# Two wide attentions of a four-layer AdaLN block: a second bank for P V, the key totals in a score bank, and inverse totals spread by DMA

## The chip, the core and the metric

The kernel runs on one core of a Trainium2 chip. Its engines are PE (TensorE, matrix products), DVE (VectorE), ACT (ScalarE), POOL (GpSimd) and SP, which here only issues DMAs. Each works through its own list of instructions in order and waits on semaphores that the others raise. The metric is the device time of one execution in microseconds (us); lower is better.

## The reference

Four AdaLN layers are applied one after another to x of 4 batches x 512 tokens x 128 features: layer norm with a shift and a scale, an attention, a gate, and the same around a feed-forward part. The change touches the attentions of layer 0 and layer 3 alone. Both have 16 heads of 64 features; layer 3 masks causally.

```python
q = (x @ Wq).reshape(b, s, H, DH)
k = (x @ Wk).reshape(b, s, H, DH)
v = (x @ Wv).reshape(b, s, H, DH)
scores = jnp.einsum('bqhd,bkhd->bhqk', q, k) * SCALE
attn = jax.nn.softmax(scores, axis=-1)
out = jnp.einsum('bhqk,bkhd->bqhd', attn, v).reshape(b, s, H * DH)
return out @ Wo + bo
```

## The kernel before

`wide_attention` is called twice, with `causal` False (layer 0, "the full attention") and True (layer 3, "the causal one"). A **head** j is one of 4 batches x 16 heads = 64; a **group** g is a pair of heads, so there are 32. Every engine's program is a loop over **windows** j, one head each, and the order within a window is written out by hand in that engine's `window(j)`. The queries and keys of 512 tokens are cut in Q = 4 chunks of 128.

The scores are computed twice. First with queries on the partitions (`scores`, L624) into two banks `s_ps`, only to take each row's maximum on DVE (`maxima`, L802, into `neg_max`). The four columns of maxima are then turned into rows by a product with the identity (`turn_max`, L634, which writes a corner of bank 1 of `s_ps`), and DVE places them as extra rows in `q_parts_b` (`place_max`, L809). Then with keys on the partitions, and the maximum taken off by those rows (`scores_t`, L640 and L644, into two banks `p_ps`), so that ACT can take the exponential (`exps`, L751, into `probs_t`). In window j, PE works on `scores` of head j, `scores_t` of head j-1, and the product with V of an older group.

For group g the work behind the exponentials is:

- POOL adds the four chunks of `probs_t` (`sum_keys`, into `key_sums` or a part of `h_feat`).
- PE multiplies with V (`times_v`, L655), chunks 0 and 1 in odd window 2g+3, 2 and 3 in even window 2g+4, into the one bank `o_ps`.
- In window 2g+4, PE adds `key_sums` over the partitions (`totals`, L666, 8 products of 128 columns, into the bank `z_ps`); DVE takes the reciprocal (`invert`, L814, 128x128); PE spreads the inverse over the partitions by products with a matrix of zeros and ones (`spread_totals`, L673, 4 products, 8 passes); ACT copies that to SBUF (`copy_totals`, L759); DVE multiplies it with `o_ps` (`normalise`, L821, into `ctx_t`).
- PE projects out (`project_out`, L681) at the end of odd window 2g+5.

At the end of each window stands half of a later group's projection to q or k (`project`, three products L79 to L81), from which ACT and DVE make the split parts (`high_of_q`, `low_of_q`, L791, and the same for k). q, k and score operands are fp32r, which PE takes in one pass; operands in plain fp32 (`turn_max`, `times_v`, `totals`, `spread_totals`, `project_out`) take two passes, and the trace counts two matmuls for each.

SP loads Wq and Wk of a group into one of two slots (L513, L514) once POOL has split the group that was there. The eight PSUM banks are `s_ps` 2, `p_ps` 2, and `qk_ps`, `o_ps`, `z_ps`, `y_ps` one each.

Of the kernel before, what the change touches and what calls it, by code (L numbers as in the profile page):

```python
# [27 lines left out]
P = 128  # L28
# [430 lines left out]
def wide_attention(core, layer, causal, wq, wk, wo, bo):  # L459
# [5 lines left out]
    QR = 5  # L465
    (loaded, x_biased, bo_gated, q_full, k_full, q_high, k_high, q_made, k_made, s_full, neg_max, max_turned, max_placed,
     probs_full, probs, masked, z_step, z_summed, z_full, z_inverse, z_spread, z_copied, o_full, ctx_made, y_full, y_gated, x_added,
     w_high, w_split, cleared) = (signal(core, n) for n in (
         "loaded", "x_biased", "bo_gated", "q_full", "k_full", "q_high", "k_high", "q_made", "k_made", "s_full", "neg_max",
         "max_turned", "max_placed", "probs_full", "probs", "masked", "z_step", "z_summed", "z_full", "z_inverse", "z_spread", "z_copied", "o_full",  # L470
         "ctx_made", "y_full", "y_gated", "x_added", "w_high", "w_split", "b_cleared"))
    wslot = [signal(core, "weights_slot0"), signal(core, "weights_slot1")]
    CLEARS = 9
    Z_STEPS = Q if causal else Q - 1

    with ExitStack() as ctx:
        tmp = lambda name, shape, dt=F32: ctx.enter_context(nc.sbuf_tensor(f"{name}_{layer}", shape, dt))
        psum = lambda name, shape: ctx.enter_context(nc.psum_tensor(f"{name}_{layer}", shape, F32))
        wq_s, wk_s = tmp("wq_slot", [P, 2, P]), tmp("wk_slot", [P, 2, P])
# [8 lines left out]
        nm = tmp("neg_max", [P, 2, Q])  # L488
        tick = tmp("tick", [P, 1])
        ctx_t = tmp("ctx_t", [P, S])  # L490
        yg = core.h[:, 2 * S:3 * S].rearrange("p (q d) -> p q d", q=Q)
        rzb = core.h[:, 2 * S:3 * S]
        more_sums = core.h[:, 0:S], core.h[:, 3 * S:4 * S]
        key_sums = lambda j: zs[:, j % 2, :] if j % 4 < 2 else more_sums[j % 2]
        spread = core.h[:, S:2 * S].rearrange("p (q d) -> p q d", q=Q)
        s_ps, p_ps = psum("s_ps", [P, 2, S]), psum("p_ps", [P, 2, S])
        qk_ps, o_ps, z_ps, y_ps = (psum(n, [P, S]) for n in ("qk_ps", "o_ps", "z_ps", "ya_ps"))
# [8 lines left out]
        turned = s_ps[0:Q, 1, 0:P]  # L506

        with nc.Block() as block:

            @block.sync  # L510
            def _(sp):
                def load(g):
                    sp.dma_start(wq_s[:, g % 2, :], wq[in_batch(g), :, :]).then_inc(wslot[g % 2].sem, 16)  # L513
                    sp.dma_start(wk_s[:, g % 2, :], wk[in_batch(g), :, :]).then_inc(wslot[g % 2].sem, 16)  # L514

                load(0)
                load(1)
                sp.dma_start(wo_sb[:], wo.rearrange("g f n -> f g n")).then_inc(loaded.sem, 16)
                sp.dma_start(bo_sb[:], bo.broadcast_to([P, P])).then_inc(loaded.sem, 16)
                for g in range(2, NG):  # L520
                    sp.wait_ge(*w_split(g - 1))
                    load(g)

            @block.gpsimd
            def _(pool):
                def split(g):
                    s = g % 2
                    pool.wait_ge(*wslot[s](32 * (g // 2) + 32))
                    if g >= 2:
                        pool.wait_ge(*k_full(g - 1))  # L530
                    for m, w in enumerate((wq_s, wk_s)):
                        last = pool.tensor_tensor(w_hi[:, s, m, :], w[:, s, :], core.zeros[:, 0:P], ALU.add)
                    last.then_inc(w_high.sem, 1)
                    pool.wait_ge(*w_high(g + 1))
                    for m, w in enumerate((wq_s, wk_s)):
                        last = pool.tensor_tensor(w_lo[:, s, m, :], w[:, s, :], w_hi[:, s, m, :].bitcast(F32),
                                                  ALU.subtract)
# [35 lines left out]
                pool.memset(spread, 0.0).then_inc(cleared.sem, 1)  # L573
# [2130 lines left out]
```

## Time and profile before

| | |
|---|---|
| time, median of 3 runs | 2638.87 us (2635.08 to 2639.13) |
| the profiled execution: time, span | 2632.71 us, 2630.7 us |
| PE busy over the span | 2164.1 us, 82% |
| DVE, ACT, POOL busy | 1781.1, 1305.8, 1035.3 us |
| reciprocals (L814) | 64, 957 to 959 ns each |
| ACT copies of the spread totals (L759) | 64, 586 to 589 ns each |

The full attention runs its windows from about 100 to 565 us of the span, the causal one from about 1950 to 2393 us. Within each, the pattern repeats every two windows, an even and an odd one ("a pair"). Matmuls are pipelined, and the profile models their ends; so PE's time is read from one start to the next.

### The profile page before, as it was taken

The numbers are of one execution on the slowest core, as the hardware profiler recorded it, in microseconds if no ns is written. First come the engines' busy times: TensorE is split into PE (matmuls) and PEld (weight loads), VectorE is DVE, ScalarE is ACT, GpSimd is POOL, SyncE is SP. The second block draws the span as 40 slices with busy tenths as digits, with TensorE's granted clock in tenths as the row PEclk, the third lists the DMA queues.
The fourth block names the chain that finished last, engine by engine and source line by source line (L and its number), as shares of the span: only waits on it lengthen the run. The fifth ranks groups of instructions, "written<-read, shape, count | busy, mean of one in ns | idle before, by whom it ended". The sixth has DMA issues, their size and how long they took to land. (4 is left out here: it accounts for less than half of the span.)

```text
span 2630.7 us, 38426 instructions
## 1 busy us (share of the span) xinstructions
PE 2164.1 (82%) x11900; PEld 1523.2 (58%) x11900; DVE 1781.1 (68%) x3566; ACT 1305.8 (50%) x2392; POOL 1035.3 (39%) x1853
## 2 busy tenths in 40 slices
PE   6699999995998799999599996489769999996052
PEld 5355555553776488888467774268546666665051
DVE  3476777665998477777499995569746766663333
ACT  3466666653787344444355554345546666653030
POOL 0566565652221433333122210034146666661415
PEclk8799999996999799999699997689879999996586
DMA  3000000001110000000121100034100000000072
GB/s 112 24 9 9 11 9 9 9 1 66 65 56 9 8 5 4 4 4 1 42 69 54 34 17 3 4 120 150 61 21 11 11 11 11 11 4 1 30 210 65
DMA packets 81289, 88.94 MB, mean 34 GB/s; under 512 B 16028, under 2 KB 64727, under 8 KB 80983
## 3 DMA queue, kind: packets, MB, share of 16 engines
q1 hardware_dynamic: 77816, 78.79, 9.6%
q0 software_dynamic: 3328, 8.33, 1.0%
q8 instruction: 77, 1.26, 0.2%
q14 instruction: 68, 0.56, 0.1%
HBM read 75.34 MB, written 11.80 MB: 33 GB/s over the span
## 5 line engine op out<-in xcount | busy, mean ns | idle before, releaser
L751 ACT ACTIVATE probs_t<-p_ps 128x512 f32<-128x512 f32 (+3 forms) x512 | 264.6, 518 | 215.2 <-PE p_ps L644 198.4
L802 DVE TENSOR_REDUCE neg_max<-s_ps 128x1 f32<-128x512 f32 (+3 forms) x512 | 295.7, 578 | 57.2 <-PE s_ps L627 32.1
L1872 DVE TENSOR_TENSOR a_low_e<-weighed_e,a_high_e 128x512 fp32r<-128x512 f32 (+1 forms) x324 | 269.5, 832 | 0.3
L655 PE MATMUL o_ps<-probs_t,v 128*64 128x512 f32 (+3 forms) x1024 | 234.8, 537 | 3.3 <-POOL probs_t L546 2.4
L79 PE MATMUL up_ps<-h_high_e,w_high_e 128*128 128x512 f32 (+1 forms) x520 | 209.6, 403 | 19.4 <-DVE h_low_e L1896 19.2
L1813 ACT CAST a_high_e<-weighed_e 128x512 fp32r<-128x512 f32 (+1 forms) x324 | 199.2, 615 | 51.6 <-DVE weighed_e L1867 50.1
L640 PE MATMUL p_ps<-q_parts,k_parts_a 128*128 128x512 f32 (+3 forms) x512 | 224.3, 438 | 0.5 <-ACT probs_t L751 0.4
L1245 ACT ACTIVATE probs_t<-p_ps 128x512 f32<-128x512 f32 (+3 forms) x256 | 111.3, 437 | 218.9 <-PE p_ps L1109 218.9
L1599 POOL TENSOR_TENSOR w_high_e<-w_slot_e,zeros 128x256 fp32r<-128x256 f32 (+3 forms) x49 | 74.6, 1523 | 365.3 <-PE up_ps L81 213.1
L81 PE MATMUL up_ps<-h_high_e,w_low_e 128*128 128x512 f32 (+1 forms) x520 | 206.8, 398 | 0.0
L80 PE MATMUL up_ps<-h_low_e,w_high_e 128*128 128x512 f32 (+1 forms) x520 | 206.6, 397 | 0.0
L640 PEld LDWEIGHTS p_ps<-q_parts,k_parts_a 128*128 128x128 f32 x512 | 98.5, 192 | 180.2 <-issue 95.2
L644 PE MATMUL p_ps<-q_parts_b,k_parts_b 128*128 128x512 f32 (+3 forms) x512 | 189.2, 369 | 4.2 <-DVE q_parts_b L809 3.7
L624 PE MATMUL s_ps<-k_parts_a,q_parts 128*128 128x512 f32 (+3 forms) x512 | 188.4, 369 | 0.4 <-DVE neg_max L802 0.4
L1131 PE MATMUL o_ps<-v,probs_t 128*128 (+1 forms) x1280 | 184.7, 275 | 0.0
L809 DVE TENSOR_TENSOR q_parts_b<-s_ps,own_tile 4x512 fp32r<-4x512 f32 x128 | 87.0, 680 | 137.2 <-PE s_ps L634 137.0
L1320 DVE TENSOR_REDUCE neg_max<-s_ps 128x1 f32<-128x512 f32 (+3 forms) x256 | 124.8, 488 | 76.5 <-PE s_ps L1092 75.3
L1825 ACT ACTIVATE activated_e<-up_ps,b_slot_e 128x512 f32<-128x512 f32 x196 | 134.7, 687 | 78.0 <-PE up_ps L81 67.0
L744 ACT CAST k_parts_a<-qk_ps 64x512 fp32r<-64x512 f32 x256 | 148.6, 580 | 49.5 <-PE qk_ps L81 43.6
L1131 PEld LDWEIGHTS o_ps<-v,probs_t 128*128 128x128 f32 x1280 | 167.7, 192 | 6.5 <-issue 2.1
L1041 POOL TENSOR_TENSOR tick<-zeros 128x1 f32<-128x1 f32 x256 | 64.0, 250 | 236.3 <-ACT probs_t L1245 236.3
L79 PE MATMUL y_ps<-a_high_e,w_high_e 128*128 128x512 f32 (+1 forms) x324 | 133.1, 411 | 24.1 <-DVE a_low_e L1872 24.0
(317 smaller groups left out, 5407.4 us busy)
## 6 DMA issues: line engine op xcount, KB each, us to landing
g_slot_e<-g_rows SPq DMA_DIRECT2D x66, 512.0 KB, 3.8
wq_slot<-l_wq SPq DMA_DIRECT2D x80, 64.0 KB, 1.8
slots_in<-zeros SPq DMA_DIRECT2D x8, 512.0 KB, 7.4
wk_slot<-l_wk SPq DMA_DIRECT2D x64, 64.0 KB, 2.0
w_slot_e<-l_w SPq DMA_DIRECT2D x16, 256.0 KB, 2.9
se_xb<-slots_in SPq DMA_DIRECT2D x16, 256.0 KB, 3.1
se_w<-l_w SPq DMA_DIRECT2D x16, 256.0 KB, 3.5
slots_out<-se_y POOLq DMA_DIRECT2D x16, 256.0 KB, 3.2
```

Of the source, the lines that this page charges most:

```text
L79: pe.matmul(out, w_hi, a_hi, start=start, stop=False, skip_group_check=True)
L80: pe.matmul(out, w_hi, a_lo, start=False, stop=False, skip_group_check=True)
L81: return pe.matmul(out, w_lo, a_hi, start=False, stop=True, skip_group_check=True)
L624: mm = pe.matmul(s_ps[:, i % 2, 0:keys(i)], q_st[:, j % QR, i * P:(i + 1) * P], k_a[:, j % 4, 0:keys(i)], start=True, stop=True)
L640: pe.matmul(into, k_a[:, j % 4, i * P:(i + 1) * P], q_st[:, j % QR, seen(i)], start=True, stop=False)
L644: pe.matmul(into, k_b[:, j % 4, i * P:(i + 1) * P], q_b[:, j % QR, seen(i)], start=False, stop=True)\
L655: mm = pe.matmul(o_ps[half(h), seen(c)], core.v[:, batch(g) * Q + c, f:f + DV], pt[:, j % 4, c, seen(c)], start=c == 0, stop=c == Q - 1, s ...
L751: act.activation(pt[:, j % 4, i, seen(i)], p_ps[:, i % 2, seen(i)], ACT.Exp).then_inc(probs.sem, 1)
L802: dve.tensor_reduce(nm[:, j % 2, i:i + 1], s_ps[:, i % 2, 0:keys(i)], AX_X, ALU.max, negate=True)\
L1131: mm = pe.matmul(o_ps[:, h % 2, i, 0:PV_COLS], pt[:, h % 2, c, i * P:(i + 1) * P], core.v[:, batch(g) * Q + c, bass.ds((in_batch(g) * hpg ...
L1813: act.copy(a_hi[:, u % 4, :], a_f[:, u % 4, :]).then_inc(a_high.sem, 1)
L1872: dve.tensor_tensor(a_lo[:, u % 4, :], a_f[:, u % 4, :], a_hi[:, u % 4, :].bitcast(F32), ALU.subtract)\
```

## The change

- `o_ps` gets two banks, used by turns (`g % 2`). The bank `z_ps` goes: the totals are written to columns 128 to 255 of bank 1 of `s_ps`, beside the turned maxima in its columns 0 to 127.
- `totals` moves from behind `scores(j, 1)` to directly ahead of `turn_max`, and waits for all maxima of head j-1. `scores(j, 1)`, which writes bank 1 again, waits in even windows for the reciprocal too.
- On DVE, `invert` stands directly behind `place_max`, ahead of the window's first maximum (before: behind it). `normalise` moves from the even window to the following odd one, ahead of its last maximum.
- `spread_totals` on PE and `copy_totals` on ACT go. SP sends each of the 8 rows of `z_inverse` that hold sums by a DMA to 64 partitions of `h_feat` (64 runs of 512 bytes each), and `normalise` waits for the eight.
- `project_out(g)` moves from the end of odd window 2g+5 to the end of even window 2g+6; the loops run one window longer. `add_to_x`, which ends a batch, moves with it to odd windows.
- `neg_max` and a copy of the identity are fp32r, so that `turn_max` is one pass.
- Three slots for Wq and Wk in place of two, since the loads now stand in SP's list between the spreading DMAs. The matrix of zeros and ones is no longer made.

```diff
-        turned = s_ps[0:Q, 1, 0:P]
+        turned, z_ps = s_ps[0:Q, 1, 0:P], s_ps[:, 1, P:2 * P]
...
+                def spread_totals(g):
+                    sp.wait_ge(*z_inverse(g + 1))
+                    if g:
+                        sp.wait_ge(*ctx_made(g))
+                    for c in range(Q):
+                        for h in range(2):
+                            row = 32 * c + 16 * h
+                            sp.dma_start(rzb[half(h), c * P:(c + 1) * P], rz[row:row + 1, :].unsqueeze(1).broadcast_to([1, DV, P]))\
+                              .then_inc(z_spread.sem, 16)
...
-                for g in range(2, NG):
-                    sp.wait_ge(*w_split(g - 1))
-                    load(g)
+                sp.wait_ge(*w_split(1))
+                load(3)
+                for g in range(NG):
+                    if g + 4 < NG:
+                        sp.wait_ge(*w_split(g + 2))
+                        load(g + 4)
+                    spread_totals(g)
...
                 def scores(j, i):
...
                         pe.wait_ge(*max_placed(j))
+                        if j % 2 == 0 and j >= 4:
+                            pe.wait_ge(*z_inverse((j - 4) // 2 + 1))
...
-                    pe.matmul(turned, nm[:, j % 2, :], core.ident[:], start=True, stop=True).then_inc(max_turned.sem, 1)
+                    pe.matmul(turned, nm[:, j % 2, :], ident_r[:], start=True, stop=True).then_inc(max_turned.sem, 1)
...
-                    if c == 0:
-                        pe.wait_ge(*ctx_made(g))
+                    if c == 0 and g >= 2:
+                        pe.wait_ge(*ctx_made(g - 1))
...
                 def totals(g):
...
                     pe.wait_ge(*z_summed(2 * g + 2))
-                    pe.wait_ge(*ctx_made(g))
+                    pe.wait_ge(*z_inverse(g))
+                    pe.wait_ge(*neg_max(min(2 * g + 4, NJ) * Q))
...
-                def spread_totals(g):
-                    pe.wait_ge(*z_inverse(g + 1))
-                    for c in range(Q):
-                        mm = pe.matmul(z_ps[:, c * P:(c + 1) * P], spread[:, c, :], rz[:], start=True, stop=True)
-                    mm.then_inc(z_spread.sem, 1)
...
                 def invert(g):
                     dve.wait_ge(*z_full(g + 1))
-                    dve.reciprocal(rz[:], z_ps[:, 0:P]).then_inc(z_inverse.sem, 1)
+                    if g:
+                        dve.wait_ge(*z_spread(128 * g))
+                    dve.reciprocal(rz[:], z_ps).then_inc(z_inverse.sem, 1)
...
                 def normalise(g):
-                    dve.wait_ge(*z_copied(g + 1))
+                    dve.wait_ge(*z_spread(128 * (g + 1)))
...
-                    dve.tensor_tensor(ctx_t[:], o_ps[:], rzb, ALU.mult).then_inc(ctx_made.sem, 1)
+                    dve.tensor_tensor(ctx_t[:], o_ps[:, g % 2, :], rzb, ALU.mult).then_inc(ctx_made.sem, 1)
```

On PE, this is the first part of an even window of the full attention that has totals (window 4), before. L624 is `scores`, L634 `turn_max`, L655 `times_v`, L640 and L644 `scores_t`, L666 `totals`, L673 `spread_totals`.

```order
L624 MATMUL s_ps<-k_parts_a,q_parts 128x512 [waits neg_max,k_high,q_made]
L634 MATMUL s_ps<-ident,neg_max 4x128 [waits neg_max]
L655 MATMUL o_ps<-probs_t,v 64x512 [waits probs]
...
L644 MATMUL p_ps<-q_parts_b,k_parts_b 128x512 [waits max_placed,k_made]
L624 MATMUL s_ps<-k_parts_a,q_parts 128x512 [waits neg_max,max_placed]
L666 MATMUL z_ps<-key_sums,z_to_rows 32x128 [waits ctx_made,z_summed]
L666 MATMUL z_ps<-key_sums,z_to_rows 32x128 x7
L640 MATMUL p_ps<-q_parts,k_parts_a 128x512 [waits probs]
...
L673 MATMUL z_ps<-z_inverse,h_feat 128x128 [waits z_inverse]
L673 MATMUL z_ps<-z_inverse,h_feat 128x128 x3
```

And the same window after the change, where the lines are L636 for `scores`, L679 for `totals`, L646 for `turn_max`, L667 for `times_v`, L652 and L656 for `scores_t`:

```order
L636 MATMUL s_ps<-k_parts_a,q_parts 128x512 [waits neg_max,k_high,q_made]
L679 MATMUL s_ps<-key_sums,z_to_rows 32x128 [waits neg_max,z_inverse,z_summed]
L679 MATMUL s_ps<-key_sums,z_to_rows 32x128 x7
L646 MATMUL s_ps<-ident_r,neg_max 4x128 [waits neg_max]
L667 MATMUL o_ps<-probs_t,v 64x512 [waits probs]
...
L656 MATMUL p_ps<-q_parts_b,k_parts_b 128x512 [waits max_placed,k_made]
L636 MATMUL s_ps<-k_parts_a,q_parts 128x512 [waits neg_max,z_inverse,max_placed]
```

The totals stand ahead of the turning, the spread is gone, and the second score waits for the reciprocal.

On DVE, an even window of the full attention (window 4) before: L809 places the maxima, L802 takes one, L814 is the reciprocal, L791 makes low parts of q, L821 normalises.

```order
L809 TENSOR_TENSOR q_parts_b<-s_ps,own_tile 4x512 [waits max_turned]
L802 TENSOR_REDUCE neg_max<-s_ps 128x1 [waits s_full]
L814 RECIPROCAL z_inverse<-z_ps 128x128 [waits z_full]
L802 TENSOR_REDUCE neg_max<-s_ps 128x1 [waits s_full]
L791 SCALAR_TENSOR_TENSOR q_parts<-qk_ps,q_parts 64x512 [waits q_high]
...
L821 TENSOR_TENSOR ctx_t<-o_ps,h_feat 128x512 [waits y_full,o_full,z_copied]
L802 TENSOR_REDUCE neg_max<-s_ps 128x1 [waits s_full]
```

After, an even window and the end of the odd one behind it; the lines are L803, L796, L810, L785 (q) and L791 (k), and L817.

```order
L803 TENSOR_TENSOR q_parts_b<-s_ps,own_tile 4x512 [waits max_turned]
L810 RECIPROCAL z_inverse<-s_ps 128x128 [waits z_spread,z_full]
L796 TENSOR_REDUCE neg_max<-s_ps 128x1 [waits s_full] x2
L785 SCALAR_TENSOR_TENSOR q_parts<-qk_ps,q_parts 64x512 [waits q_high]
...
L791 TENSOR_TENSOR k_parts_b<-qk_ps,k_parts_a 64x512 [waits k_high]
L817 TENSOR_TENSOR ctx_t<-o_ps,h_feat 128x512 [waits y_full,o_full,z_spread]
L796 TENSOR_REDUCE neg_max<-s_ps 128x1 [waits s_full]
```

The reciprocal has moved ahead of the first maximum of its window, and the normalising one window on, where it waits for the DMAs (`z_spread`).

## Rows read from the trace of the kernel before

**Rows 1.** Windows of both attentions: us, each engine's busy us (instructions), granted clock.

```profile
160.00:520.00 360.00, 350.07 (x1900) 194.22 (x1902) 254.14 (x379) 229.36 (x397) 216.72 (x231) 1.00 0.03 9
2000.00:2360.00 360.00, 341.55 (x2367) 219.13 (x2368) 248.01 (x430) 224.30 (x449) 234.49 (x578) 1.00 0.04 10
```

**Rows 2.** Waits of PE from 160 to 520 us: total us, times, longest.

```profile
PE s_ps L634 <- DVE neg_max L802: 9.1, 24, 0.4
```

**Rows 3.** Timeline of PE, one pair, full attention: start, us, instruction, [idle <-releaser].

```profile
291.00 0.40 PE L624 MATMUL s_ps<-k_parts_a,q_parts 128*128 128x512 f32 x1
291.32 0.38 PE L634 MATMUL s_ps<-ident,neg_max 128*4 128x128 f32 x2
291.64 1.08 PE L655 MATMUL o_ps<-probs_t,v 128*64 128x512 f32 x4
...
293.22 0.39 PE L624 MATMUL s_ps<-k_parts_a,q_parts 128*128 128x512 f32 x1
293.54 0.64 PE L666 MATMUL z_ps<-h_feat,z_to_rows 128*32 128x128 f32 x16
294.11 0.50 PE L640 MATMUL p_ps<-q_parts,k_parts_a 128*128 128x512 f32 x1
294.45 0.40 PE L644 MATMUL p_ps<-q_parts_b,k_parts_b 128*128 128x512 f32 x1
...
296.35 0.40 PE L644 MATMUL p_ps<-q_parts_b,k_parts_b 128*128 128x512 f32 x1
296.59 1.05 PE L673 MATMUL z_ps<-z_inverse,h_feat 128*128 128x128 f32 x8
...
297.71 0.39 PE L640 MATMUL p_ps<-q_parts,k_parts_a 128*128 128x512 f32 x1
...
298.88 0.39 PE L624 MATMUL s_ps<-k_parts_a,q_parts 128*128 128x512 f32 x1
...
301.30 0.39 PE L644 MATMUL p_ps<-q_parts_b,k_parts_b 128*128 128x512 f32 x1
301.53 0.40 PE L624 MATMUL s_ps<-k_parts_a,q_parts 128*128 128x512 f32 x1
...
306.43 0.40 PE L624 MATMUL s_ps<-k_parts_a,q_parts 128*128 128x512 f32 x1
```

**Rows 4.** Timeline of DVE in the same even window.

```profile
291.75 0.68 DVE L809 TENSOR_TENSOR q_parts_b<-s_ps,own_tile 4x512 fp32r<-4x512 f32 x1 [1.89 <-PE s_ps L634]
...
294.25 0.96 DVE L814 RECIPROCAL z_inverse<-z_ps 128x128 f32<-128x128 f32 x1 [1.23 <-PE z_ps L666]
...
298.30 0.69 DVE L821 TENSOR_TENSOR ctx_t<-o_ps,h_feat 128x512 f32<-128x512 f32 x1 [0.38 <-ACT h_feat L759]
```

**Rows 5.** Timeline of PE, one pair of the causal attention.

```profile
2153.24 0.38 PE L634 MATMUL s_ps<-ident,neg_max 128*4 128x128 f32 x2 [0.22 <-DVE neg_max L802]
...
2159.58 0.38 PE L634 MATMUL s_ps<-ident,neg_max 128*4 128x128 f32 x2
...
2161.13 0.28 PE L624 MATMUL s_ps<-k_parts_a,q_parts 128*128 128x256 f32 x1
...
2165.45 0.50 PE L79 MATMUL qk_ps<-h_high,w_high 128*128 128x512 f32 x1 [0.37 <-DVE q_parts L791]
...
2166.77 0.38 PE L634 MATMUL s_ps<-ident,neg_max 128*4 128x128 f32 x2 [0.23 <-DVE neg_max L802]
```

**Rows 6.** Timeline of SP at the start of the full attention: DMAs issued back to back.

```profile
72.67 0.42 SPq L513 DMA_DIRECT2D wq_slot<-l_wq  x1
73.14 0.43 SPq L514 DMA_DIRECT2D wk_slot<-l_wk  x1
...
74.09 0.58 SPq L519 DMA_DIRECT2D bo_sb<-l_bo  x1
```

**Rows 7.** DMA view, 294 to 300 us: packets, MB, share of 16 engines; us to landing.

```profile
q1 hardware_dynamic: 288, 0.13, 7.6%
...
wk_slot<-l_wk SPq DMA_DIRECT2D x1, 64.0 KB, 1.9
```

More of the change, by code:

```diff
@@ L526, in split @@
                 def split(g):
[L527 to L528 removed]
+                    s, r = g % 2, g % WS
+                    pool.wait_ge(*wslot[r](32 * (g // WS) + 32))
                     if g >= 2:
@@ L654, in times_v @@
                         f = (in_batch(g) * 2 + h) * DV
-                        mm = pe.matmul(o_ps[half(h), seen(c)], core.v[:, batch(g) * Q + c, f:f + DV], pt[:, j % 4, c, seen(c)],
+                        mm = pe.matmul(o_ps[half(h), g % 2, seen(c)], core.v[:, batch(g) * Q + c, f:f + DV], pt[:, j % 4, c, seen(c)],
                                        start=c == 0, stop=c == Q - 1, skip_group_check=True)
@@ L693, in window @@
                         scores(j, 0)
+                    if has_v and chunk:
+                        totals(g)
                     if has_t:
@@ L701, in window @@
                         scores(j, 1)
-                    if has_v and chunk:
-                        totals(g)
                     if has_t:
@@ L711, in window @@
                         scores_t(j - 1, 2)
-                    if has_v and chunk:
-                        spread_totals(g)
                     if j < NJ:
@@ L729, in _ @@
                 pe.wait_ge(*loaded(32))
-                for j in range(NJ + 4):
+                for j in range(NJ + 5):
                     window(j)
@@ L770, in window @@
                     if 1 <= j <= NJ:
-                        for i in range(3):
+                        for i in range(Q):
                             exps(j - 1, i)
-                    if j % 2 == 0 and 4 <= j < 2 * NG + 4:
-                        copy_totals((j - 4) // 2)
-                    if 1 <= j <= NJ:
-                        exps(j - 1, 3)
                 act.wait_ge(*cleared(CLEARS))
@@ L783, in _ @@
                     high_of_k(h, other).then_inc(k_high.sem, 1)
-                for j in range(NJ + 4):
+                for j in range(NJ + 1):
                     window(j)
@@ L834, in window @@
                 def window(j):
-                    t, g = j // 2 + 1, (j - 4) // 2
-                    ends = j % 2 == 0 and 0 <= g < NG
+                    t = j // 2 + 1
                     if 1 <= j <= NJ:
                         place_max(j - 1)
+                    if j % 2 == 0 and 4 <= j < 2 * NG + 4:
+                        invert((j - 4) // 2)
                     for i in range(Q):
-                        if i == 3 and ends:
-                            normalise(g)
+                        if i == 3 and j % 2 and j >= 5:
+                            normalise((j - 5) // 2)
                         if j < NJ:
@@ L845, in window @@
                             (low_of_k if j % 2 else low_of_q)(2 * t + i - 1)
-                        if i == 0 and ends:
-                            invert(g)
-                    if j % 2 == 0 and j >= 6 and ((j - 6) // 2) % G == G - 1:
-                        add_to_x(((j - 6) // 2) // G)
+                    if j % 2 and j >= 7 and ((j - 7) // 2) % G == G - 1:
+                        add_to_x(((j - 7) // 2) // G)
                 dve.wait_ge(*cleared(CLEARS))
```

64 lines of the change are left out of this document (27 added, 37 removed).

## Prediction

> **What bounds the kernel now.** I read the busy times by stretch first. In both attentions PE is busy nearly all the time, 350.07 of 360 us in the full one and 341.55 of 360 in the causal one, with the granted clock at 1.00, its level of 2.4 GHz; DVE has 254.14 and 248.01, ACT and POOL less [rows 1]. So these stages last as long as PE's list, plus what PE waits. Next its waits: in the full attention the turning of the maxima waits for DVE once a pair, 24 times for 9.1 us, 0.38 each [rows 2], and that is nearly all. The reader is to see in PE's timeline that an even window takes 7.88 us (291.00 to 298.88) and an odd one 7.55 (to 306.43), 15.43 a pair, and that the matmuls follow each other without a hole but for that one wait [rows 3]. The causal attention takes 13.53 us a pair (2153.24 to 2166.77), of which PE waits 0.37 at a projection and 0.23 at the turning [rows 5]. DVE's timeline says where these waits come from: in the even window it stands 1.23 us for the totals and 0.38 for ACT's copy [rows 4], and its last maximum of the window, for which the turning waits, comes that much later. Each of these steps comes from the chain totals, reciprocal, spread, copy, product, which the change takes apart.
>
> **The change part by part, full attention, per pair.**
>
> *The spread goes from PE.* From the `scores_t` matmul at 296.35 to the next at 297.71 are 1.36 us, with the spread and one score between them. Without it these are two steps of one fp32r matmul, 0.23 each (301.30 to 301.53): 0.46. Gain 0.90 [rows 3].
>
> *Totals beside the turning, in one pass.* Before, from a score over the turning to the product with V takes 0.64 (291.00 to 291.64), and from a score over the totals to the second matmul of `scores_t` takes 1.23 (293.22 to 294.45), where two plain steps take 0.46 [rows 3]. So the even window pays 0.64 + 0.77 = 1.41. After, it pays 0.32 into the totals (293.22 to 293.54), 0.57 through them (293.54 to 294.11), and a turning t: 0.89 + t. The odd window paid 0.64 and now pays 0.23 + t. No row of before has an fp32r turning. The fp32 one takes 0.32 to the next start with two passes (291.32 to 291.64), so t lies between 0 and 0.32; I take half, 0.16, as it has half the passes. Gain (1.41 - 1.05) + (0.64 - 0.39) = 0.61; by the bounds 0.29 to 0.93.
>
> *A new wait: the second score of an even window needs the reciprocal.* It stands on PE in order, so the rest of the window waits behind it. Count from the window's first score. The turning starts at 0.89, since the totals stand ahead of it. Before, DVE places 0.43 after the turning's start (291.32 to 291.75) [rows 3, 4]; with one pass I take 0.35: 1.24. Placing takes 0.68 and the reciprocal 0.96 [rows 4]: done at 2.88, and about 3.0 with the signal and a fresh weight load. PE would be there at 0.89 + 0.16 + 1.58 (from V's product to the second score, 291.64 to 293.22) = 2.63 [rows 3]. Loss 0.35; the bounds are 0, if DVE's two overlap more than I let them, and 0.96, the whole reciprocal. The first maximum, now behind the reciprocal, ends near 3.6, and the third score that needs it stands at about 4: no loss.
>
> *The odd window.* `normalise` and its wait of 0.38 for ACT leave the even window [rows 4], so the turning no longer waits: gain 0.38 [rows 2]. `project_out` moves to the even window at its own price: nothing in the sum, and since it stands ahead of the projection to k, the low parts of q that this waits for are ready. `normalise` comes into the odd window. There the second score stands 2.02 after the window's start (301.53 - 298.88, less the wait of 0.38 and 0.25 of the turning) and runs for 0.40 [rows 3]; from its result at 2.4 DVE goes through two maxima, two low parts, `normalise` and the last maximum, six at 0.6 to 0.7 (the rows of DVE have 0.68 and 0.69): 6.4. PE has in this window 7.55 - 0.38 - 0.25 and less `project_out`, which like the spread has 8 passes and is put at 0.90, so 6.0, and is at the next totals, which wait for that maximum, at 6.34. Loss 0.1.
>
> Sum: -0.90 - 0.61 + 0.35 - 0.38 + 0.10 = -1.44, 15.43 to 13.99 us.
>
> **The causal attention, per pair.** The same eight passes of spread give 0.90; totals and turning, with the mask's matmul between, 0.5; PE's waits of 0.37 and 0.23 go [rows 5]. But PE is sooner at the second score, since its product with V there has fewer columns: 1.55 after the turning's start (2159.58 to 2161.13) [rows 5], 1.4 with one pass, while the reciprocal is done 0.35 + 0.68 + 0.96 + 0.1 = 2.1 after it. Loss 0.7. The odd window, whose maxima are shorter but whose PE list is shorter still, gets 0.3 of waiting at the totals. Sum -0.90 - 0.50 - 0.60 + 0.70 + 0.30 = -1.00.
>
> **The eight DMAs.** They are off the path if they land before `normalise` is due. SP issues back to back every 0.47 us (72.67 to 73.14), and the one broadcast that it has took 0.58 [rows 6]; a load lands 1.9 us after its issue [rows 7]. So the last lands 7 x 0.47 + 1.9 = 5.2 us after the reciprocal, 6.0 by the slower issue. The even window of the full attention will last 7.88 - 0.90 - 0.36 + 0.90 + 0.35 = 7.87 us, of which 5.0 are left at the reciprocal's end (2.9), and `normalise` is due 2.4 and four instructions of 0.67, so 5.1, into the odd one: 10.1 after the reciprocal. In the causal attention, whose pair is 1.5 us shorter, it is about 8.6. Slack 2.6 to 4 us at least, so they cost nothing. Behind them on SP stand only the loads, two windows ahead of need with three slots. If the cover is gone, DVE stands at `normalise`, the last maximum behind it is late, and PE's totals and turning with it.
>
> A transfer from SBUF to SBUF, all of one DMA from one row, is not in the trace. The packets of two loads took 7.6% of 16 engines over 6 us, 25 ns each of 288 [rows 7]. Eight DMAs of 64 runs, with 16 signals each, are 640 packets, 16 us on one engine and 1.0 us on sixteen. The Trainium skill (DMA: Bandwidth & Descriptors, "Why a DMA increments its semaphore by 16 and not by 1") states how many engines take part: the largest number up to 16 that divides the slowest dimension over 1 of both sides. Here both have 64, so by that rule it is sixteen; no row of before has a source of one row.
>
> **The rest.** Thirty pairs in each attention have both windows whole: 30 x 1.44 + 30 x 1.00 = 73 us. The windows before the first totals win the turning alone, some 2 us in all. At each end the last group pays the DMAs, 5.2, where the spread and what leads to the product took 1.7 (296.59 to 298.30) [rows 3, 4]: 7 us lost for two, against some 3 that the last windows still win. `add_to_x`, two DVE instructions like those of 0.69, delays a placing in the odd window's wake as it did in the even one's: nothing, with bounds of 1.4 x 6 = 8 us. Sum about -71.
>
> **How the numbers follow.** The profiled execution took 2632.71 us for a span of 2630.7; minus 71 is 2562. The median of the runs, 2638.87, lies 6 above it and would give 2568. I predict **2565 us**. What a measurement can tell from no change is 0.2%, 5 us.
>
> **The rivals.**
>
> - *DVE becomes the bound (0.12).* With the reciprocal ahead of all maxima, each even window hangs on turning, placing, reciprocal, score, maximum. For it: PE's list would fall to 13.5 us a pair and DVE's own chain, with its waits for PE, comes to about the same. If each pair lost 0.6 us more than I put, the gain would be 71 - 36 = 35: about 2602. Against it: DVE is busy 254 of 360 us [rows 1], so it has 30% to give.
> - *The waits mostly overlap (0.06).* If the reciprocal is in time for the second score, 30 x 0.35 + 30 x 0.7 = 31 us more: about 2534.
> - *The DMAs come late, slower (0.07).* If the one row as source puts them on one engine, they land 16 + 1.9 = 18 us after the reciprocal, 7.9 and 9.4 after they are due. Each pair then waits that long: 30 x 7.9 + 30 x 9.4 = 519 us on top of the forecast, about 3084. The point from which it decides is a landing 10.1 + 1.4 = 11.5 us after the reciprocal in the full attention, 9.6 in the causal one, where the loss eats the gain. Against it: the sum by rows is 5 to 6 us. The Trainium skill's rule on the engines (same page and section) speaks against it.
> - *The path isn't PE's (0.03).* If the chain of maxima set the pace and PE only filled it, the matmuls taken away would come back as waits at the turning, and the time would stay at 2639. Against it: PE waits 0.38 in 15.43 us.
>
> My forecast, a gain of 45 to 95 us, has 0.72. Faster by over 0.2%: 0.72 + 0.12 + 0.06 = 0.90; within 0.2%: 0.03; slower: 0.07. The range of 2530 to 2605 takes in the unknown turning (60 x 0.32 = 19 us each way), the wait for the reciprocal and the first two rivals, and leaves out the last two.
>
> **What would show it.** PE's timeline of a pair: no L673, totals directly ahead of a single turning, 14.0 us from score to score of two windows on in the full attention and 12.5 in the causal one, and a hole of about 0.35 (0.7) at the second score of even windows, ended by DVE's reciprocal. ACT without L759. DVE's `normalise` without a wait for a DMA, and the DMAs landing 5 to 6 us after the reciprocal. It is wrong if `normalise` waits for `h_feat`'s DMAs, if the hole at the second score is over 1 us, or if the turning in odd windows still waits for DVE.

## The result and the profile after

The changed kernel takes **2566.72 us** (median of 4 runs, 2561.10 to 2569.78) against 2639.0 of the kernel before in the same comparison: ratio 0.9721, 95% interval 0.9694 to 0.9748. The forecast was 2565 us, faster. (The section on time before says that the full attention runs from about 100 to 565 us; its last instruction on DVE ends at 602 us. No number of the forecast hangs on that.)

The profiled execution took 2567.81 us. The windows of both attentions, to hold against [rows 1]: us, each engine's busy us (instructions), granted clock, DMA share, GB/s.

```profile
160.00:500.00 340.00, 334.06 (x1744) 180.50 (x1737) 267.37 (x393) 221.18 (x388) 229.47 (x244) 1.00 0.21 29
1930.00:2290.00 360.00, 340.33 (x2328) 213.03 (x2328) 271.86 (x475) 228.22 (x465) 260.90 (x637) 1.00 0.24 32
```

PE is busy as before, with the granted clock at 1.00, its level of 2.4 GHz. DVE has gone from 70.6% to 78.6% and from 68.9% to 75.5%: it does the same work in a shorter time. The waits of PE in the same two windows, where [rows 2] had the turning:

```profile
PE p_ps L656 <- DVE q_parts_b L803: 2.2, 3, 0.7
PE s_ps L636 <- DVE z_inverse L810: 1.0, 3, 0.3
```

```profile
PE s_ps L636 <- DVE z_inverse L810: 10.5, 30, 0.4
PE s_ps L679 <- DVE neg_max L796: 8.3, 29, 1.1
```

The wait at the turning is gone. In the causal attention two new ones stand once a pair, at the second score (0.35 each) and at the totals (0.29). The list counts from the modelled end of the matmul before; read from one start to the next, these two holes are 0.51 and 0.33, and that is how they are counted from here on. The full attention has almost none in the list, but it has the same two holes, too short for it. They stand in PE's timeline of one pair (L636 `scores`, L679 `totals`, L646 `turn_max`, L667 `times_v`, L652 and L656 `scores_t`), which answers to [rows 3]:

```profile
327.24 0.40 PE L636 MATMUL s_ps<-k_parts_a,q_parts 128*128 128x512 f32 x1
327.74 0.64 PE L679 MATMUL s_ps<-h_feat,z_to_rows 128*32 128x128 f32 x16
328.31 0.22 PE L646 MATMUL s_ps<-ident_r,neg_max 128*4 128x128 f32 x1
328.46 1.08 PE L667 MATMUL o_ps<-probs_t,v 128*64 128x512 f32 x4
...
329.81 0.40 PE L656 MATMUL p_ps<-q_parts_b,k_parts_b 128*128 128x512 f32 x1
330.22 0.47 PE L636 MATMUL s_ps<-k_parts_a,q_parts 128*128 128x512 f32 x1
330.52 0.40 PE L652 MATMUL p_ps<-q_parts,k_parts_a 128*128 128x512 f32 x1
...
335.19 0.40 PE L636 MATMUL s_ps<-k_parts_a,q_parts 128*128 128x512 f32 x1
335.43 0.22 PE L646 MATMUL s_ps<-ident_r,neg_max 128*4 128x128 f32 x1
335.58 1.08 PE L667 MATMUL o_ps<-probs_t,v 128*64 128x512 f32 x4
...
341.17 0.40 PE L636 MATMUL s_ps<-k_parts_a,q_parts 128*128 128x512 f32 x1
```

A pair is 341.17 - 327.24 = 13.93 us (15.43 before). From the score to the totals are 0.50, where a score before the totals took 0.32 [rows 3]: 0.18 of waiting. From 329.81 to 330.22 are 0.41 where 0.23 is a plain step: 0.18 again, and the step behind that score is 0.30 and not 0.23. DVE in the same stretch (L817 normalises, L796 takes a maximum, L803 places, L810 is the reciprocal), beside [rows 4]:

```profile
326.30 0.69 DVE L817 TENSOR_TENSOR ctx_t<-o_ps,h_feat 128x512 f32<-128x512 f32 x1
326.91 0.68 DVE L796 TENSOR_REDUCE neg_max<-s_ps 128x1 fp32r<-128x512 f32 x1
328.57 0.68 DVE L803 TENSOR_TENSOR q_parts_b<-s_ps,own_tile 4x512 fp32r<-4x512 f32 x1 [0.98 <-PE s_ps L646]
329.18 0.94 DVE L810 RECIPROCAL z_inverse<-s_ps 128x128 f32<-128x128 f32 x1
...
337.59 0.69 DVE L796 TENSOR_REDUCE neg_max<-s_ps 128x1 fp32r<-128x512 f32 x1 [0.50 <-PE s_ps L636]
...
340.23 0.69 DVE L817 TENSOR_TENSOR ctx_t<-o_ps,h_feat 128x512 f32<-128x512 f32 x1
```

The last maximum ends at 327.59 and the totals start at 327.74; the reciprocal ends at 330.12 and the score starts at 330.22. In the odd window DVE stands 0.50 for PE's second score (337.59); from there on it works without a stop to the last maximum. The normalising, due 10.1 after that reciprocal, has no wait: its DMAs are there. SP in the same stretch, and the line of its spreading DMAs over the whole kernel (issue ns least, median, most; who waited; landing):

```profile
330.14 5.14 SPq L523 DMA_DIRECT2D h_feat<-z_inverse  x8
```

```profile
L523 SPq DMA_DIRECT2D h_feat<-z_inverse x512: 463/597/1782, 121.0 to 2312.2; - x171
...
  DVE ctx_t L817: 28.7, 4
...
DMA to landing us min/median/max: 2.5/2.7/3.9
```

The causal attention has the same two holes, longer. PE's timeline there (L639 is the mask on a score), beside [rows 5]:

```profile
2112.30 0.23 PE L639 MATMUL s_ps<-causal_mask,ident_bf 128*128 128x128 bf16 x1
2112.79 0.64 PE L679 MATMUL s_ps<-h_feat,z_to_rows 128*32 128x128 f32 x16 [0.26 <-DVE neg_max L796]
2113.36 0.22 PE L646 MATMUL s_ps<-ident_r,neg_max 128*4 128x128 f32 x1
...
2114.45 0.46 PE L656 MATMUL p_ps<-q_parts_b,k_parts_b 128*128 128x512 f32 x1
2115.27 0.36 PE L636 MATMUL s_ps<-k_parts_a,q_parts 128*128 128x256 f32 x1 [0.35 <-DVE z_inverse L810]
```

Of 64 normalisings 4 wait for a DMA, 7.2 us each: the last two groups of each attention, which have no other work in front. One of them in DVE's timeline:

```profile
547.18 0.69 DVE L817 TENSOR_TENSOR ctx_t<-o_ps,h_feat 128x512 f32<-128x512 f32 x1 [7.18 <-DMA h_feat<-z_inverse]
```

Worked out from the two traces (first to last instruction of DVE in each call), the full attention goes from 515.6 to 473.9 us and the causal one from 457.3 to 423.5: 75.4 us together, of a span that is 64.6 shorter. The other 10.8 stand in parts that the change does not touch, 9.3 of them in the slot experts, whose same code took between 66.2 and 75.5 us over the profiles of this study.

### The profile page after: what moved, and what is told of

It reads as the page before. It is cut to its first block and busy times, and to the rows that moved or that the text cites. A ratio compares the mean times of both kernels' runs of the same rounds, so it can differ in the third digit from the quotient of the medians.

```text
span 2566.1 us, 37648 instructions
## 1 busy us (share of the span) xinstructions
PE 2088.4 (81%) x11260; PEld 1472.3 (57%) x11260; DVE 1782.2 (69%) x3566; ACT 1263.6 (49%) x2328; POOL 1039.3 (41%) x1851
## 5 line engine op out<-in xcount | busy, mean ns | idle before, releaser
L757 ACT ACTIVATE probs_t<-p_ps 128x512 f32<-128x512 f32 (+3 forms) x512 | 257.9, 517 | 205.3 <-PE p_ps L656 188.9
L796 DVE TENSOR_REDUCE neg_max<-s_ps 128x1 fp32r<-128x512 f32 (+3 forms) x512 | 296.6, 579 | 75.4 <-PE s_ps L639 46.9
L667 PE MATMUL o_ps<-probs_t,v 128*64 128x512 f32 (+3 forms) x1024 | 234.4, 537 | 1.8 <-POOL probs_t L560 1.8
L652 PE MATMUL p_ps<-q_parts,k_parts_a 128*128 128x512 f32 (+3 forms) x512 | 219.3, 428 | 2.3 <-ACT probs_t L757 2.3
L1240 ACT ACTIVATE probs_t<-p_ps 128x512 f32<-128x512 f32 (+3 forms) x256 | 111.3, 437 | 218.9 <-PE p_ps L1104 218.9
L636 PE MATMUL s_ps<-k_parts_a,q_parts 128*128 128x512 f32 (+3 forms) x512 | 187.8, 368 | 12.1 <-DVE z_inverse L810 11.5
L652 PEld LDWEIGHTS p_ps<-q_parts,k_parts_a 128*128 128x128 f32 x512 | 98.8, 193 | 170.1 <-issue 87.7
L656 PE MATMUL p_ps<-q_parts_b,k_parts_b 128*128 128x512 f32 (+3 forms) x512 | 188.0, 367 | 4.1 <-DVE q_parts_b L803 3.8
L1315 DVE TENSOR_REDUCE neg_max<-s_ps 128x1 f32<-128x512 f32 (+3 forms) x256 | 124.9, 488 | 76.6 <-PE s_ps L1087 75.4
L1820 ACT ACTIVATE activated_e<-up_ps,b_slot_e 128x512 f32<-128x512 f32 x196 | 134.7, 687 | 77.2 <-PE up_ps L81 66.2
L803 DVE TENSOR_TENSOR q_parts_b<-s_ps,own_tile 4x512 fp32r<-4x512 f32 x128 | 87.1, 680 | 120.7 <-PE s_ps L646 120.7
```

The source lines that it names most:

```text
L636: mm = pe.matmul(s_ps[:, i % 2, 0:keys(i)], q_st[:, j % QR, i * P:(i + 1) * P], k_a[:, j % 4, 0:keys(i)], start=True, stop=True)
L652: pe.matmul(into, k_a[:, j % 4, i * P:(i + 1) * P], q_st[:, j % QR, seen(i)], start=True, stop=False)
L656: pe.matmul(into, k_b[:, j % 4, i * P:(i + 1) * P], q_b[:, j % QR, seen(i)], start=False, stop=True)\
L667: mm = pe.matmul(o_ps[half(h), g % 2, seen(c)], core.v[:, batch(g) * Q + c, f:f + DV], pt[:, j % 4, c, seen(c)], start=c == 0, stop=c == Q ...
L757: act.activation(pt[:, j % 4, i, seen(i)], p_ps[:, i % 2, seen(i)], ACT.Exp).then_inc(probs.sem, 1)
L796: dve.tensor_reduce(nm[:, j % 2, i:i + 1], s_ps[:, i % 2, 0:keys(i)], AX_X, ALU.max, negate=True)\
```

## The experiments

All are compared with the kernel before. "Attentions" is the length of both calls in the profile, worked out as above; it leaves the rest of the program out and so tells small differences better than the whole time. The pairs are medians of the distance from each turning to the second one after it; with sixteen DMAs these distances scatter from 12 to 19 us.

| kernel | time, us | ratio to before, 95% interval | attentions, us | pair, full / causal |
|---|---|---|---|---|
| before | 2639.0 | | 972.9 | 15.43 / 13.53 |
| changed | 2566.72 | 0.9721, 0.9694 to 0.9748 | 897.4 | 13.92 / 12.28 |
| turning in fp32 | 2579.86 | 0.9788, 0.9772 to 0.9804 | 915.9 | 14.17 / 12.56 |
| eight passes put back | 2611.64 | 0.9912, 0.9896 to 0.9929 | 950.6 | 14.79 / 13.17 |
| totals in the idle bank | 2533.84 | 0.9615, 0.9599 to 0.9631 | 868.1 | 13.55 / 11.60 |
| sixteen DMAs | 2760.07 | 1.0484, 1.0460 to 1.0507 | 1097.4 | 16.02 / 16.24 |
| four DMAs | 2566.22 | 0.9736, 0.9719 to 0.9752 | 899.3 | 13.90 / 12.28 |
| DVE + 1, even windows | 2574.75 | 0.9775, 0.9759 to 0.9792 | 909.2 | 13.91 / 12.67 |
| DVE + 1, odd windows | 2601.24 | 0.9866, 0.9849 to 0.9882 | 933.5 | 14.50 / 12.87 |
| before with fp32r turning | 2616.73 | 0.9930, 0.9913 to 0.9946 | 948.7 | 14.98 / 13.12 |
| idle bank, DVE + 1, odd | 2546.10 | 0.9654, 0.9623 to 0.9684 | 882.5 | 13.66 / 11.75 |

My theory was that of the forecast: PE's list sets the pace, and the gain is what leaves it, less two holes. The rivals: DVE's chain sets it; the DMAs are late.

**The turning in fp32 again**

```diff
-        nm = tmp("neg_max", [P, 2, Q], F32R)
+        nm = tmp("neg_max", [P, 2, Q])
...
-                    pe.matmul(turned, nm[:, j % 2, :], ident_r[:], start=True, stop=True).then_inc(max_turned.sem, 1)
+                    pe.matmul(turned, nm[:, j % 2, :], core.ident[:], start=True, stop=True).then_inc(max_turned.sem, 1)
```

> The changed kernel with the turning in fp32 again (two passes) and nothing else. If PE's list sets the pace, the forecast's term t goes from 0.15 to 0.32 in both windows of a pair, and the reciprocal, which hangs on the turning through the placing, comes later in the even one: +0.4 to 0.5 us a pair, 60 pairs, +25 to 30 us on the changed kernel. If DVE's chain sets the pace and PE has time to spare, about 0 to +10 us.

Measured: the attentions 18.4 us longer, 0.25 and 0.28 a pair. Less than PE's list asks for, more than nothing. PE's timeline of that kernel, the head of an even window and of the odd one behind it (lines as in the changed kernel):

```profile
232.66 0.40 PE L636 MATMUL s_ps<-k_parts_a,q_parts 128*128 128x512 f32 x1
233.17 0.64 PE L679 MATMUL s_ps<-key_sums,z_to_rows 128*32 128x128 f32 x16
233.60 0.38 PE L646 MATMUL s_ps<-ident,neg_max 128*4 128x128 f32 x2
233.91 1.08 PE L667 MATMUL o_ps<-probs_t,v 128*64 128x512 f32 x4
...
240.62 0.39 PE L636 MATMUL s_ps<-k_parts_a,q_parts 128*128 128x512 f32 x1
240.94 0.38 PE L646 MATMUL s_ps<-ident,neg_max 128*4 128x128 f32 x2
241.25 1.08 PE L667 MATMUL o_ps<-probs_t,v 128*64 128x512 f32 x4
```

All of it is paid in the odd window: from the score to the product with V it takes 0.63 (240.62 to 241.25) where the changed kernel takes 0.39 (335.19 to 335.58), and the window from score to score is 6.21 long in place of 5.96 (median). In the even window the second pass costs almost nothing: behind the totals, which are fp32 too, the fp32 turning starts 0.43 after them and not 0.57, and the product follows 0.31 behind it and not 0.15, together 0.74 for 0.72. The hole ahead of the totals is as long as before, 0.51 (232.66 to 233.17) for 0.50, so nothing of the longer turning lies in it. The odd window is the one in which DVE's last maximum ends last, and the chain to that maximum begins on PE: turning, product, second score, and from there DVE. A longer turning puts off all of it.

**Eight passes put back where the spread stood**, read by nobody:

```diff
+                def no_spread(g):
+                    pe.wait_ge(*ctx_made(g))
+                    for c in range(Q):
+                        pe.matmul(o_ps[:, (g + 1) % 2, c * P:(c + 1) * P], core.ident[:], core.ident[:], start=True, stop=True,
+                                  skip_group_check=True)
...
                         scores_t(j - 1, 2)
+                    if has_v and chunk:
+                        no_spread(g)
```

> The changed kernel with four fp32 products of 128x128 by 128 columns (eight passes) put back on PE where the spread stood, identity by identity into the bank of P V that is idle, read by nobody. If PE's list sets the pace, +0.9 us a pair, 60 pairs, +54 us. If the pace is now that of DVE's chain (the rival with 0.12, or the one with 0.03), the products lie in PE's waits: 0 to +20 us, and the holes at the second score and at the totals shrink by what they take.

Measured: 53.2 us longer in the attentions, 0.88 and 0.89 a pair. The forecast's first term, 0.90, is shown as it was put, and also that the even window has no room on PE.

**The totals in the bank of P V that is idle**

```diff
-        turned, z_ps = s_ps[0:Q, 1, 0:P], s_ps[:, 1, P:2 * P]
+        turned = s_ps[0:Q, 1, 0:P]
+        z_ps = lambda g: o_ps[:, (g + 1) % 2, 0:P]
...
-                        if j % 2 == 0 and j >= 4:
-                            pe.wait_ge(*z_inverse((j - 4) // 2 + 1))
...
-                    if c == 0 and g >= 2:
+                    if c == 0 and g >= 1:
                         pe.wait_ge(*ctx_made(g - 1))
+                        pe.wait_ge(*z_inverse(g))
...
-                    pe.wait_ge(*z_inverse(g))
-                    pe.wait_ge(*neg_max(min(2 * g + 4, NJ) * Q))
+                    pe.wait_ge(*ctx_made(g))
```

> The changed kernel with the totals in the bank of P V that is idle instead of half of the second score bank: the second score no longer waits for the reciprocal, the totals no longer wait for DVE's last maximum; the product with V of the next group waits for both instead, half a pair or more later. If these two holes are what keeps the gain from being larger: 0.2 to 0.4 us a pair less in the full attention, 0.5 to 0.8 in the causal one, -15 to -30 us. If the holes only mark where DVE's chain is the bound, they come back at the turning or at the next score, and the time stays within 8 us of the changed kernel.

Measured: 2533.84 us, the attentions 29.4 shorter, 0.37 and 0.68 a pair. The two holes of the full attention were 0.18 each, 0.36 together: all of it came back as gain. In the causal one 0.68 came back of some 0.84: 0.51 at the score (0.82 from 2114.45 to 2115.27 in the changed kernel, 0.31 here) and 0.33 at the totals (0.49 from 2112.30 to 2112.79, 0.16 here). Of the difference 0.11 stands in the odd window, between the turning and the product with V (0.29 for 0.18); the trace names nothing that PE waits for there. PE's timeline of this kernel around the totals of a causal window (here L635 is the score, L638 its mask, L678 the totals, L645 the turning, L655 `scores_t`):

```profile
2104.21 0.23 PE L638 MATMUL s_ps<-causal_mask,ident_bf 128*128 128x128 bf16 x1
2104.37 0.64 PE L678 MATMUL o_ps<-key_sums,z_to_rows 128*32 128x128 f32 x16
2104.94 0.22 PE L645 MATMUL s_ps<-ident_r,neg_max 128*4 128x128 f32 x1
...
2106.03 0.47 PE L655 MATMUL p_ps<-q_parts_b,k_parts_b 128*128 128x512 f32 x1
2106.34 0.28 PE L635 MATMUL s_ps<-k_parts_a,q_parts 128*128 128x256 f32 x1
```

0.16 from the mask to the totals, 0.31 to the second score: the two holes are gone. This is the fastest kernel of the study; its ratio is 0.0106 below that of the changed kernel.

**Sixteen DMAs of 32 partitions in place of eight of 64**

```diff
-                            sp.dma_start(rzb[half(h), c * P:(c + 1) * P], rz[row:row + 1, :].unsqueeze(1).broadcast_to([1, DV, P]))\
-                              .then_inc(z_spread.sem, 16)
+                            for n in range(2):
+                                part = slice(64 * h + 32 * n, 64 * h + 32 * n + 32)
+                                sp.dma_start(rzb[part, c * P:(c + 1) * P], rz[row:row + 1, :].unsqueeze(1).broadcast_to([1, 32, P]))\
+                                  .then_inc(z_spread.sem, 16)
```

> The changed kernel with each of the eight spreading DMAs cut into two of 32 partitions: sixteen issues a group, the same bytes. If what counts is SP's issue of 0.62 us each, the last lands about 12 us after the reciprocal, 2.0 us after the product is due in the full attention and 3.6 in the causal one, and every pair waits that long: 30 x 2.0 + 30 x 3.6 + 10 at the tails = +180 us. If the eight already were late or had much more cover than I say, or if an issue costs by its size, the time moves by the tails alone: +5 to +15 us.

Measured: 200 us longer in the attentions, 74.6 and 125.4. SP's time per issue counts, not the bytes: the slack is used up by eight more issues. SP in the full attention (L525 is the spreading DMA):

```profile
330.92 10.06 SPq L525 DMA_DIRECT2D h_feat<-z_inverse  x16
```

These are 0.63 from issue to issue; 15 x 0.63 and 2.2 for landing (median of this kernel) are 11.6 us, 1.5 after the 10.1 at which the product was due. The waits of DVE and of PE in the full attention show the chain that the forecast named (L819 normalises, L798 is the maximum behind it, L681 the totals):

```profile
DVE ctx_t L819 <- DMA h_feat<-z_inverse: 34.9, 20, 2.7
```

```profile
PE s_ps L681 <- DVE neg_max L798: 34.5, 19, 2.8
```

What PE waits is to 0.4 us what DVE waited. But it is less than the pairs lost. Over the 21 pairs of this stretch the step from the score to the totals averages 2.13 us where it was 0.50, and a whole pair 16.14 where it was 14.08 (averages, with the ends of batches): 1.6 of 2.1 is the wait, and some 0.4 lies in matmuls that took longer. Over all pairs of the causal attention the wait is 2.6 of 3.7. The windows of this kernel (columns as above; the granted clock is the third number from the end):

```profile
160.00:500.00 340.00, 302.77 (x1518) 163.47 (x1518) 230.38 (x342) 193.09 (x339) 197.91 (x210) 0.95 0.11 25
1980.00:2340.00 360.00, 293.62 (x1781) 183.66 (x1781) 210.00 (x366) 178.78 (x365) 202.35 (x500) 0.87 0.10 24
```

The granted clock was 1.00 in the changed kernel. Here PE stands still once a pair, and in parts of both attentions the lower level of 1.2 GHz is granted, which makes 0.95 and 0.87 on average. In the full attention 5% of the 13.6 us that a pair has besides that step would be 0.7, against some 0.4 found. So in the full attention the DMAs were less late than I put (1.6 for 2.0), and the clock made up for it.

**Four DMAs of two rows each**

```diff
-                        for h in range(2):
-                            row = 32 * c + 16 * h
-                            sp.dma_start(rzb[half(h), c * P:(c + 1) * P], rz[row:row + 1, :].unsqueeze(1).broadcast_to([1, DV, P]))\
-                              .then_inc(z_spread.sem, 16)
+                        rows = rz[32 * c:32 * c + 32:16, :]
+                        sp.dma_start(rzb[:, c * P:(c + 1) * P], rows.unsqueeze(1).broadcast_to([2, DV, P]))\
+                          .then_inc(z_spread.sem, 16)
```

> The changed kernel with four spreading DMAs a group instead of eight, each of two source rows for all 128 partitions. If what counts is SP's issue (0.62 us each), the last lands some 2.5 us sooner, the pairs are as before, and only the two tails, with two products each behind the DMAs, gain: -8 to -12 us on the changed kernel. The other theory is that of the forecast's rival with few engines: the slowest dimension of the source is now 2, not 64. The trace of the changed kernel has 928 packets in a stretch of 19 us with 15.6% of 16 engines; less the 288 of two loads at 25 ns, these are about 63 ns for each of the 640 packets of a group. On two engines that is 18 us or more a group instead of 2.5 a DMA, 8 to 10 us after the product is due: +480 to +600 us. The Trainium skill (DMA: Bandwidth & Descriptors, Why a DMA increments its semaphore by 16 and not by 1) states a rule by which it would be two engines.

Measured: no change (the attentions 1.9 us longer). Both theories missed. The two tail groups in the DMA view of this kernel and of the changed one, 540 to 560 us in each (packets, MB, share of 16 engines):

```profile
q1 hardware_dynamic: 1040, 0.52, 8.7%
```

```profile
q1 hardware_dynamic: 1280, 0.53, 24.9%
```

0.087 x 16 x 20 us over 1040 packets is 26.8 ns each, against 62 with eight DMAs. A group has 520 packets in place of 640: 512 of data and 8 signals, two for each DMA, where the eight DMAs have sixteen each. So four DMAs do run on two engines. The Trainium skill (DMA: Bandwidth & Descriptors, "Why a DMA increments its semaphore by 16 and not by 1") has the rule: as many engines take part as the largest number up to 16 that divides the slowest dimension over 1 of both sides, and each of them posts a signal. The trace agrees, with two signals and sixteen. But on two engines a packet takes 27 ns, not the 63 that I carried over from sixteen: 260 x 27 = 7.0 us, and the tail's wait is 7.8 where it was 7.2:

```profile
548.27 0.69 DVE L816 TENSOR_TENSOR ctx_t<-o_ps,h_feat 128x512 f32<-128x512 f32 x1 [7.76 <-DMA h_feat<-z_inverse]
```

With eight DMAs the issue sets the pace, 32 KB in 0.64 us; with four the engines do, at nearly the same rate.

**One more maximum on DVE (0.68 us), in even or in odd windows.** The odd one has `== 1` in place of `== 0`; there the instruction stands behind the product and ahead of the last maximum, not ahead of the product as its expectation says:

```diff
                         if i == 3 and j % 2 and j >= 5:
                             normalise((j - 5) // 2)
+                        if i == 3 and j % 2 == 0 and 4 <= j < NJ:
+                            dve.tensor_reduce(extra[:], core.own_tile[:], AX_X, ALU.max)
```

> The changed kernel with one more maximum over 128x512 on DVE (about 0.65 us, its result unused) ahead of the last maximum of each even window. If PE's list and the two holes set the pace, the full attention doesn't notice it, as DVE stands about 1.1 us before the placing there, and the causal one pays what its shorter slack doesn't cover, about 0.3 a pair: +5 to +15 us. If DVE is the bound (the rival with 0.12), every instruction of it costs its whole time: 60 x 0.65 = +39 us.

> The same instruction in each odd window, ahead of the product. There the totals wait for DVE's last maximum (0.18 in the full, 0.33 in the causal attention), so the chain second score, maxima, low parts, product, last maximum is the one that ends last, and the whole of it should show: 60 x 0.65 = +39 us. If those holes are only slack that comes back elsewhere, as with an instruction in the even window: +5 to +15 us.

Measured: in even windows 0.5 us in the full attention and 11.3 in the causal one (0.39 a pair); in odd ones 15.5 and 20.5 (0.58 and 0.59 a pair). In the odd windows DVE's chain ends last, and PE's waits of that kernel in the full attention show where (L680 is the totals):

```profile
PE s_ps L680 <- DVE neg_max L797: 16.7, 24, 0.7
```

In the even windows DVE has room, for all of 0.68 in the full attention and for 0.3 of it in the causal one. DVE as a whole is not the bound, but it is in one window of two.

**The kernel before, with the fp32r turning alone**

```diff
-        nm = tmp("neg_max", [P, 2, Q])
+        nm = tmp("neg_max", [P, 2, Q], F32R)
+        ident_r = tmp("ident_r", [P, P], F32R)
...
-                    pe.matmul(turned, nm[:, j % 2, :], core.ident[:], start=True, stop=True).then_inc(max_turned.sem, 1)
+                    pe.matmul(turned, nm[:, j % 2, :], ident_r[:], start=True, stop=True).then_inc(max_turned.sem, 1)
```

> The kernel before with the turning in fp32r and nothing else of the change. The forecast's term gives 0.16 less in each of two windows, and the changed kernel with the turning undone was 0.25 to 0.28 slower a pair: 60 x 0.26 and a few early windows, -15 to -20 us on the kernel before. If the turning is hidden there behind DVE's chain: 0 to -5 us. With the 15 that undoing it costs the changed kernel it tells whether this part of the gain stands by itself.

Measured: 24.2 us shorter in the attentions, 0.45 and 0.41 a pair; some 19 in the whole time, which is in the range, but a pair gained more than the 0.26 that I expected. One pass saves 0.17 from the turning to the product with V, and the step into it is 0.22, like that between two fp32r matmuls, where it was 0.32 [rows 3]:

```profile
301.23 0.39 PE L626 MATMUL s_ps<-k_parts_a,q_parts 128*128 128x512 f32 x1
301.45 0.22 PE L636 MATMUL s_ps<-ident_r,neg_max 128*4 128x128 f32 x1
301.60 1.08 PE L657 MATMUL o_ps<-probs_t,v 128*64 128x512 f32 x4
```

In the even window it gets both; in the odd one, where the turning waits for DVE, only the first. So this part stands by itself. It is worth a third of the 75 us when it is done alone, and a quarter (18.4) when it is taken back from the whole, where the even window's turning stands behind the totals.

**The idle bank with the extra maximum in odd windows**: the edits of the third and of the seventh experiment together.

> The version with the totals in the idle bank of P V, and in it the same extra maximum on DVE in each odd window that cost the changed kernel 35 to 38 us. If that version runs at the length of PE's list (PE waits for nothing inside its pairs), DVE has room and the instruction costs 0 to +6 us on it. If DVE's chain is the next thing right behind, the pair grows again by most of 0.6: +25 to +35 us.

Measured: 14.4 us longer in the attentions than with the idle bank alone, 0.11 and 0.15 a pair (most of the rest at the ends of batches and in a few longer pairs of the causal attention). Neither number was met, but the mechanism is nearer to the first: of 0.68 about 0.55 are hidden. That version runs close to the length of PE's list, with some half a microsecond of room on DVE in odd windows.

## Why the prediction was right, step by step

*What bounds the kernel.* PE's list, plus its waits: right for the even windows (eight passes cost 0.88 of 0.90). For the odd ones it was right before the change, and after it only nearly: there a chain ends last that begins on PE and ends on DVE (turning, product with V, second score, maxima, low parts, product, last maximum), which the forecast had as a loss of 0.1 and not as a change of what is bound. 0.25 more at its head and 0.68 more on DVE cost 0.25 and 0.58 a pair.

*The spread, 0.90.* 0.88 and 0.89.

*Totals beside the turning, t = 0.16.* t is 0.15 (328.31 to 328.46). The even window takes 1.22 from score to product, 1.04 without the hole (1.05 was forecast); the odd one 0.39 (0.39).

*The new wait at the second score, 0.35 and 0.70.* The right place and releaser, mis-sized: 0.18 and about 0.5, with some 0.07 in the step behind it. The reciprocal ends 1.81 after the turning's start, not 1.99 (328.31 to 330.12): the placing starts 0.26 behind it, not 0.35, and each DVE instruction starts a little before the last one's end.

*The odd window.* The turning's wait of 0.38 is gone, as put; that `normalise` made it is read from the traces, and no run moved `normalise` alone. The totals wait 0.18 (forecast 0.1) and 0.33 (0.3).

*The sums.* A pair 13.93 for 13.99 and 12.28 for 12.53; the causal attention gained 0.25 a pair more than forecast. 0.1 to 0.2 of that is the shorter wait for the reciprocal, and 0.09 the two waits that went, which were 0.39 and 0.30 from start to start and not 0.37 and 0.23.

*The eight DMAs.* Off the path in all pairs, as put: due 10.1 after the reciprocal in the full attention and 8.5 in the causal one (forecast 10.1 and 8.6). They land later than the 5.2 to 6.0 forecast, 7.2: from issue to issue are 0.64 us (5.14 / 8) and not 0.47, and landing takes 2.7 and not 1.9. So the slack is 2.9 and 1.3 us, where the forecast had 2.6 to 4, too much for the causal attention. Late DMAs were nearer than the rival's sum said, and sixteen issues show their price. The rival's own condition, one engine, did not happen: each DMA posts sixteen signals. At the 27 ns a packet of the four DMAs, 640 packets on one engine would be an estimated 17 us, near the 16 of its price; it was not run.

*The rest.* The tails lose 9 us, not 4: two groups wait at the end of each attention, 7.2 each, where the forecast had the last one alone, at 5.2. `add_to_x` costs what was put: a batch's last pair is 1.3 us longer than the others in the full attention where it was 0.55 longer before, and 0.25 where it was 1.0. Together the pairs gave 9 us more than forecast and the tails 5 less, so the attentions lost 75 for 71. That the median came within 2 us of 2565 is in part luck, as these terms cancel.

*The rivals.* That DVE becomes the bound has a part of the truth, odd windows, at 0.18 and 0.33 a pair and not 0.6. "The waits mostly overlap" did not happen by itself; the idle bank brought it about, at 2534, the time that was given for it. That the number fits is luck: the rival took away 0.35 and 0.70 at the score alone, the run 0.37 and 0.68 at the score and at the totals together.

## What to carry to other kernels

Giving a result a place in a bank that others write saves a bank and buys a wait: look which bank is idle in that very window, and which of the two next writers comes later. A short matmul in two passes behind a one-pass one costs its second pass and a dearer step into it (0.16 and 0.10 here), so count the starts of its neighbours too; directly behind another two-pass matmul the same one cost 0.02. When a window is bound by a chain that goes over two engines, what stands at its head on the first engine costs its whole time, however much that engine waits later in the window. A transfer that is "off the path" has a slack in microseconds: work it out for the shortest pair that uses it, count its issues before its bytes, and add the end of the loop, where nothing covers it.

## What the hardware showed that I had not expected

- A DMA of 64 runs of 512 bytes from one SBUF row over sixteen engines showed 62 ns for each packet; from two rows on two engines 27 ns. Both arrive at about the same time (7.2 and 7.8 us after the reciprocal). Why a packet shows more than twice the time when sixteen engines read one row was not tried.
- The granted clock, 1.00 in both attentions, averaged 0.95 and 0.87 with the sixteen DMAs, where PE stood still once a pair, on average 1.6 and 2.6 us longer than before: the pairs grew by 2.1 and 3.7.
- An fp32 turning (128 columns, 4 rows out) cost 0.24 us more than an fp32r one when it stood behind an fp32r score, and 0.02 more directly behind the fp32 totals. A recorded pass is no unit of time: one of the spread's eight, over 128 columns, took 0.10 us (0.81 from 296.59 to 297.40 in the kernel before), an fp32r matmul over 512 columns 0.23.
